# Attention of a macaron block: written out without loops, in another order, with the load of a pair in eight transfers

## The chip, the cores and the metric

The kernel runs on one core of a Trainium2 chip. The metric is the time of one execution on the device in microseconds (us), the median of several. A profiled execution gives the trace from which all rows below are read.

## The reference

A block of two feed-forward halves around causal attention, in float32, on x of shape (2, 2048, 256):

```
x = x + 0.5 * ffn(layernorm(x))            # 256 -> 1024 -> 1024 -> 256, weights +-1, relu
x = x + attention(layernorm(x))            # 16 heads of 16, 2048 keys, causal softmax, w_o, b_o
x = x + 0.5 * ffn(layernorm(x))
```

## The kernel before

The work stands in three stages. The first makes layer norm, the first feed-forward and the projections, chunk by chunk of 512 tokens (8 chunks), and writes Q and K (each as a high and a low float16 part, `qk_scr`) and V (`v_scr`) to DRAM. The second is the attention, which the change touches. The third normalizes the contexts, projects them, adds them and makes the second feed-forward.

The attention goes over 16 pairs of heads (8 pairs in each of 2 sequences). A pair's Q and K lie in one of two buffers (`qk_buf`), with every head's 16 rows four times below each other (high and low parts in the combinations that are to be multiplied). Over this the work of a pair has two halves:

- The row maxima. A "unit" (t, r) multiplies the 128 queries of tile t with up to 512 keys of chunk r for both heads (`pe_item`, L571; on the diagonal four small matmuls add the mask, L576) into one of two pairs of banks, `ffn_acc` and `ffn_tr`, in turns. VectorE reduces it to maxima (`dve_item`, L591). There are 40 units in a pair: tile t has t // 4 + 1 of them. After the last unit of a chunk VectorE makes the chunk's maxima (L594 to L600); a "turn" transposes them on TensorE (L580), VectorE copies the result to `m_row` (L604), and SyncE carries it as extra rows into the query buffer (`sp_rows`, L610), where the score product subtracts it. A unit or a turn waits until VectorE is done with the item before the last one, as each has one of the two banks.
- The scores. 20 steps (2, 4, 6 and 8 for the four chunks of 512 queries), each with four slots: 128 keys by up to 512 queries of one head. TensorE makes a slot's scores transposed, with four matmuls of 32 columns (`scores`, L1227), into one of three PSUM banks; ScalarE takes the exponential (L1187) into `probs`; on the diagonal GpSimd masks it (L1140); three steps later TensorE multiplies the step's four slots with V (`products`, L1248), and at a chunk's end ScalarE evacuates the context (L1176) and SyncE stores it (L1092).

Scores and products of a pair and maxima of the next run side by side on TensorE, in an order written out by hand. A pair has 80 points (4 for each step), and `PV_POINTS` says for each step behind which of its slots the products come, `OWN_POINTS` and `AHEAD_POINTS` behind which point each item of the maxima comes. Of a pair's maxima the first `LEAD` = 21 units are done ahead, while the pair before has its scores; the others in the pair's own time. The order ahead of the first pair is spread over the end of the first stage and the start of the attention. `TURN_DELAY` puts a turn some units behind its chunk's last unit.

SyncE issues the transfers in order: in each pair the rows of the third chunk's turn, then the load of the next pair (`load_pair`, L304 to L306: 16 transfers of 16 rows for Q and K, and one for V), the stores of the contexts and the other turns' rows. TensorE waits for the load at the start of step `LOAD_STEP` = 9 (`load_wait`).

Two pairs make a "body". The first body (pairs 0 and 1) and the last (14 and 15) are written out; the six between them are one hardware loop on each engine, with waits on values in registers. One exponential in a body has another bank than the rotation of three would give it.

In the last pair TensorE makes the first output projection behind step 14, when VectorE has normalized the first contexts. VectorE comes to that after its last maxima.

Of the kernel before, what the change touches and what calls it, by code (L numbers as in the profile page):

```python
# [28 lines left out]
P = 128  # L29
# [4 lines left out]
CH = 512  # L34
# [15 lines left out]
BODY_PAIRS = 2  # L50
BODIES = BATCH * PAIRS // BODY_PAIRS
# [4 lines left out]
LEAD = 21  # L56
# [193 lines left out]
def build(nc, x, w_q, w_k, w_v, w_o, b_o, k0, k1, k2, s0, s1, s2, out):  # L250
# [8 lines left out]
    with ExitStack() as top:  # L259
# [241 lines left out]
        def with_turns(lo, hi):  # L501

            seq = []
            for n in range(lo, hi):
                seq.append(units[n])
                seq += [("turn", i) for i in range(QCH - 1) if last_unit[i] + TURN_DELAY[i] == n]
            return seq

        AHEAD = with_turns(0, LEAD)
        OWN = with_turns(LEAD, UNITS) + [("turn", QCH - 1)]  # L510
        assert len(AHEAD) == len(AHEAD_POINTS) and len(OWN) == len(OWN_POINTS)
        assert len(AHEAD) + len(OWN) == S_USES and S_USES % 2 == 0
# [17 lines left out]
        def schedule(u, last):  # L530

            plan = [[] for _ in range(4 * STEPS)]
            work = [(u, x) for x in OWN] + [(1 - u, x) for x in AHEAD]
            for use, ((buf, x), point) in enumerate(zip(work, OWN_POINTS + AHEAD_POINTS)):
                if buf == u or not last:
                    plan[point].append((buf, x, use))
            return plan

        def diagonal(s):
            return chunk_of[s] * TPC <= step_slots(s)[0][0]  # L540

        body_steps = [(u, s) for u in range(BODY_PAIRS) for s in range(STEPS)]
        LOAD_STEP = AHEAD_POINTS[0] // 4
        OUT_PROJ_STEP = STEPS - 6
        EXPS, NSTEP = 4 * len(body_steps), len(body_steps)

        def bank(k):

            return 1 if k == EXPS - 1 else k % ST_BANKS

        def bank_free(k):

            return next(n for n in range(k - 1, k - EXPS, -1) if bank(n % EXPS) == bank(k)) + 1
# [68 lines left out]
        with ExitStack() as st:  # L622
# [352 lines left out]
            def _(pe):  # L975
# [82 lines left out]
                pe.wait_ge(qk_in[0], 256)  # L1058
# [21 lines left out]
        with ExitStack() as st:  # L1080
# [8 lines left out]
            def _(sp):  # L1089
# [5 lines left out]
                def body(it, last):  # L1095
                    for u in range(BODY_PAIRS):
                        pair = it * BODY_PAIRS + u
                        base = pair * S_USES + len(AHEAD)
                        turns = [(b, x[1], use) for step in schedule(u, last and u == 1) for b, x, use in step if x[0] == "turn"]
                        order = [turns[0], "load", 0, 1, turns[1]] + turns[2:3] + [2] + turns[3:4] + [3]  # L1100
                        for x in order:
                            if x == "load":
                                wait(sp, se.pv_done, pair * STEPS)
                                if last and u == 1:
                                    load_ctx(sp, 0, 0)
                                else:
                                    load_pair(sp, 1 - u, pair + 1)
                                continue
                            if last and u == 1 and x == QCH - 2:
                                wait(sp, sc.ctx_n, 1)  # L1110
                                load_ctx(sp, 0, 1)
                            if isinstance(x, int):
                                store(pair, pair * QCH + x, x)
                            else:
                                sp_rows(sp, x[0], x[1], base + x[2])

# [3 lines left out]
                body(0, False)  # L1120
                with sp.Fori(1, BODIES - 1) as it:
                    body(it, False)
                body(BODIES - 1, True)
# [3 lines left out]
            @block.gpsimd  # L1127
            def _(pool):
                def body(it):
                    for g, (u, s) in enumerate(body_steps):  # L1130
                        if not diagonal(s):
                            continue
                        i = chunk_of[s]
                        for par in range(2):
                            kb, _, c0 = step_slots(s)[2 * par]
                            w = (kb - TPC * i + 1) * P - c0
                            pool.wait_ge(se.exp_done, it * EXPS + 4 * g + 2 * par + 2)
                            pool.sem_inc(se.gate_pool, 1)
                            view = probs[:, g % P_SLOTS, 2 * par:2 * par + 2, c0:c0 + w]
                            nc.gpsimd.affine_select(out=view, in_=view, compare_op=ALU.is_ge, fill=0.0,  # L1140
                                                    base=c0 - (kb - TPC * i) * P, pattern=[[0, 2], [1, w]],
                                                    channel_multiplier=-1).then_inc(se.mask_done, 1)

                with pool.Fori(0, BODIES - 1) as it:
                    body(it)
                body(BODIES - 1)

            @block.vector
            def _(dve):
                for n in range(len(EARLY), len(AHEAD)):  # L1150
                    dve_early(n)

                def body(it, last):
                    for u in range(BODY_PAIRS):
                        pair = it * BODY_PAIRS + u
                        for step in schedule(u, last and u == 1):
                            for buf, x, use in step:
                                i = x[1] if x[0] == "turn" else x[1] // TPC
                                owner = pair if buf == u else pair + 1
                                dve_item(buf, x, pair * S_USES + len(AHEAD) + use, (len(AHEAD) + use) % 2, owner * QCH + i)  # L1160

                with dve.Fori(0, BODIES - 1) as it:
                    body(it, False)
                body(BODIES - 1, True)

            @block.scalar
            def _(act):
                ends = [g + PV_LAG for g, (u, s) in enumerate(body_steps) if s + 1 == STEPS or chunk_of[s + 1] != chunk_of[s]]

                def body(it, first=False, last=False):  # L1170
                    def evacuate(n, body=0):

                        stored = BODY_PAIRS * QCH * 8
                        wait(act, se.pv_done, it * NSTEP + (body * NSTEP + ends[n] - PV_LAG + 1))
                        wait(act, ctx_st[n % 2], it * stored + (body * stored + n // 2 * 16))
                        nc.scalar.activation(ctx_out[:, n % 2, :], ctx_ps[:, :], ACT.Copy).then_inc(se.ctx_done, 1)  # L1176

                    for g, (u, s) in enumerate(body_steps):
                        for j, (kb, h, c0) in enumerate(step_slots(s)):
                            k = 4 * g + j  # L1180
                            if first and k == 4 * (P_SLOTS - 1):
                                act.wait_ge(sa.qk_st, NCH * 128)
                                act.wait_ge(sa.v_st, NCH * 64)
                            if j == 0:
                                wait(act, se.pv_done, it * NSTEP + (g - P_SLOTS + 1))
                            wait(act, se.st_ready, it * EXPS + k + 1)
                            nc.scalar.activation(probs[:, g % P_SLOTS, j, c0:CH], st_ps[bank(k)][:, c0:CH], ACT.Exp,  # L1187
                                                 scale=exp_scale[:, 0:1]).then_inc(se.exp_done, 1)
                            if j == PV_POINTS[s] and g in ends:
                                evacuate(ends.index(g))  # L1190
                            if j == PV_POINTS[s] and g + NSTEP in ends and not first:
                                evacuate(ends.index(g + NSTEP), -1)
                    if last:
                        act_ln_sqrt(ln3, 0)
                        for n, g in enumerate(ends):
                            if g >= NSTEP:
                                evacuate(n)
# [245 lines left out]
```

## Time and profile before

| | |
|---|---|
| median of 3 runs | 1677.49 us (1674.79 to 1678.34) |
| the profiled execution | 1676.74 us, its span 1675.0 us |
| granted clock of TensorE, mean of the span | 0.984 |
| TensorE (PE) busy | 1611.7 us, 96% |
| VectorE (DVE) busy | 1146.3 us, 68% |
| ScalarE (ACT) busy | 950.0 us, 57% |
| attention stage | first scores at 461.95 us, last at 1288.9 us |

Busy time is the union of an engine's instructions; a matmul's end is modelled, so a busy TensorE is not one at its peak. PEld is TensorE's load of weights, SPq the issue of transfers by SyncE. A row of a stretch gives its start and end, its length, the busy us (and instructions) of PE, PEld, DVE, ACT and POOL, the granted clock, the busy share of the DMA engines and their GB/s. The granted clock is a share of 2.4 GHz: 0.50 is the lower of its two levels, 1.2 GHz.

### The profile page before, as it was taken

The numbers are of one execution on the slowest core, as the hardware profiler recorded it, in microseconds if no ns is written. First come the engines' busy times: TensorE is split into PE (matmuls) and PEld (weight loads), VectorE is DVE, ScalarE is ACT, GpSimd is POOL, SyncE is SP. The second block draws the span as 40 slices with busy tenths as digits, with TensorE's granted clock in tenths as the row PEclk, the third lists the DMA queues.
The fourth block names the chain that finished last, engine by engine and source line by source line (L and its number), as shares of the span: only waits on it lengthen the run. The fifth ranks groups of instructions, "written<-read, shape, count | busy, mean of one in ns | idle before, by whom it ended". The sixth has DMA issues, their size and how long they took to land.

```text
span 1675.0 us, 40078 instructions
## 1 busy us (share of the span) xinstructions
PE 1611.7 (96%) x14224; PEld 730.4 (44%) x14224; DVE 1146.3 (68%) x1747; ACT 950.0 (57%) x1704; POOL 159.7 (10%) x320
## 2 busy tenths in 40 slices
PE   7999999999999998999999989999997899999998
PEld 3555555554533333333333323333332455555554
DVE  6534554355588887887878878788987556666632
ACT  3222332322289998898988979889997222222211
POOL 4200000000011110111111111111111000000000
PEclk9999999999989999999999999999999899999999
DMA  5011103110232111221122211222212111113000
GB/s 173 1 51 50 50 0 88 50 50 0 70 83 65 48 40 52 65 59 41 45 55 65 59 37 45 58 65 59 64 43 100 51 51 51 50 50 113 13 13 13
DMA packets 115791, 89.43 MB, mean 53 GB/s; under 512 B 76080, under 2 KB 95152, under 8 KB 115632
## 3 DMA queue, kind: packets, MB, share of 16 engines
q1 hardware_dynamic: 115632, 87.20, 18.0%
q8 instruction: 114, 1.87, 0.5%
q14 instruction: 45, 0.37, 0.1%
HBM read 49.15 MB, written 37.75 MB: 52 GB/s over the span
## 4 chain that ended last, share of the span: by engine, by line
PE 91%; ACT 3%; issue 2%; DVE 2%; DMA 1%; SPq 0%; DVEq 0%; ACTq 0%
PE ffn_mm L403 26%; PE ffn_mm L1227 17%; PE ffn_mm L1248 14%; PE ffn_mm L389 7%; PE ffn_acc L419 7%; PE ffn_acc L571 5%; PE ffn_tr L571 5%; PE ffn_mm L670 3%; ACT probs L1187 2%; PE ffn_acc L682 2%; PE ffn_acc L491 1%; PE ffn_tr L376 1%; PE ffn_tr L576 1%; DVE qk L1308 1%; DMA qk<-ctx_scr 1%
## 5 line engine op out<-in xcount | busy, mean ns | idle before, releaser
L1187 ACT ACTIVATE probs<-ffn_mm,exp_scale 128x512 f32<-128x512 f32 (+3 forms) x1280 | 706.5, 643 | 100.2 <-PE ffn_mm L1227 94.9
L1227 PE MATMUL ffn_mm<-qk 66*32 66x512 f16 (+7 forms) x5120 | 415.9, 360 | 26.0 <-issue 20.6
L591 DVE TENSOR_REDUCE m_part<-ffn_acc 128x2 f32<-128x1024 f32 (+1 forms) x314 | 351.2, 1118 | 78.7 <-PE ffn_acc L571 45.1
L403 PE MATMUL ffn_mm<-ffn_h1h,w 128*128 128x512 f16 x1024 | 388.2, 379 | 0.0
L403 PE MATMUL ffn_mm<-ffn_h1l,w 128*128 128x512 f16 x1024 | 388.1, 379 | 0.0
L591 DVE TENSOR_REDUCE m_part<-ffn_tr 128x2 f32<-128x1024 f32 (+3 forms) x326 | 328.0, 1006 | 30.2 <-PE ffn_tr L576 15.5
L1248 PE MATMUL ffn_mm<-probs,v 128*32 128x512 f32 (+3 forms) x2560 | 308.8, 540 | 3.3 <-POOL probs L1140 0.8
L449 ACT ACTIVATE ffn_h2h<-ffn_mm 128x512 f16<-128x512 f32 x128 | 76.6, 598 | 300.2 <-PE ffn_mm L403 299.1
L1227 PEld LDWEIGHTS ffn_mm<-qk 66*32 66x32 f16 (+1 forms) x5120 | 132.0, 94 | 255.2 <-ACT probs L1187 137.5
L456 DVE SCALAR_TENSOR_TENSOR ffn_h2l<-ffn_mm,ffn_h2h 128x512 f16<-128x512 f32 x128 | 86.5, 687 | 191.9 <-ACT ffn_h2h L449 191.9
L1140 POOL TENSOR_SCALAR_AFFINE_SELECT probs<-probs 128x256 f32<-128x256 f32 (+1 forms) x256 | 109.4, 428 | 739.5 <-ACT probs L1187 739.4
L449 ACT ACTIVATE ffn_h1h<-ffn_mm 128x512 f16<-128x512 f32 x128 | 76.4, 598 | 135.9 <-PE ffn_mm L389 135.7
L403 PEld LDWEIGHTS ffn_mm<-ffn_h1l,w 128*128 128x128 f16 x1024 | 100.2, 98 | 117.3
L403 PEld LDWEIGHTS ffn_mm<-ffn_h1h,w 128*128 128x128 f16 x1024 | 100.2, 98 | 117.2 <-issue 0.7
L571 PE MATMUL ffn_acc<-qk 64*128 64x512 f16 (+1 forms) x628 | 118.2, 372 | 3.2 <-DVE m_part L591 2.4
L571 PE MATMUL ffn_tr<-qk 64*128 64x512 f16 (+3 forms) x652 | 114.9, 347 | 0.4
L419 PE MATMUL ffn_acc<-w,ffn_h2h 128*128 128x256 f16 x512 | 113.8, 273 | 0.3 <-DVE ffn_h2l L456 0.3
L419 PE MATMUL ffn_acc<-w,ffn_h2l 128*128 128x256 f16 x512 | 113.7, 273 | 0.0
L456 DVE SCALAR_TENSOR_TENSOR ffn_h1l<-ffn_mm,ffn_h1h 128x512 f16<-128x512 f32 x128 | 88.4, 692 | 33.1 <-ACT ffn_h1h L449 32.7
L389 PE MATMUL ffn_mm<-ffn_xh,w 128*128 128x512 f16 x256 | 99.6, 389 | 4.9 <-DVE ffn_xl L435 4.9
L389 PE MATMUL ffn_mm<-ffn_xl,w 128*128 128x512 f16 x256 | 99.5, 389 | 0.0
L1248 PEld LDWEIGHTS ffn_mm<-probs,v 128*32 128x32 f32 x2560 | 74.3, 110 | 34.5 <-ACT ctx_out L1176 8.2
(104 smaller groups left out, 1089.8 us busy)
## 6 DMA issues: line engine op xcount, KB each, us to landing
qk<-qk_scr SPq DMA_DIRECT2D x256, 64.0 KB, 2.6
ctx_scr<-ctx_out SPq DMA_DIRECT2D x64, 256.0 KB, 2.8
qk<-ctx_scr SPq DMA_DIRECT2D x64, 256.0 KB
v_scr<-v_pad SPq DMA_DIRECT2D x32, 256.0 KB, 2.9
v<-v_scr SPq DMA_DIRECT2D x16, 512.0 KB, 4.5
x_res<-L_attn_x SPq DMA_DIRECT2D x8, 512.0 KB, 3.9
qk_scr<-qk_hi SPq DMA_DIRECT2D x32, 128.0 KB, 1.8
qk_scr<-qk_lo SPq DMA_DIRECT2D x32, 128.0 KB, 1.8
```

The costliest lines, as they stand in the source:

```text
L389: ins = nc.tensor.matmul(f.mm[:, m % 4, :], w0[:, kt, m * P:(m + 1) * P], part[:, kt, :], start=(kt == 0 and part is f.xh), stop=(kt == DT ...
L403: ins = nc.tensor.matmul(f.mm[:, m % 4, :], w1[:, kt, m * P:(m + 1) * P], part[:, kt, :], start=(kt == 0 and part is f.h1h), stop=(kt == H ...
L419: ins = nc.tensor.matmul(f.acc[:, t // 2, t % 2 * D:(t % 2 + 1) * D], part[:, kt, t * P:(t + 1) * P], w2[:, kt, :], start=(kt == 0 and par ...
L449: nc.scalar.activation(dst[:, m, :], f.mm[:, m % 4, :], ACT.Relu).then_inc(hi, 1)
L456: nc.vector.scalar_tensor_tensor(out=dst[:, m, :], in0=f.mm[:, m % 4, :], scalar=0.0, in1=src[:, m, :], op0=ALU.max, op1=ALU.subtract).the ...
L571: ins = nc.tensor.matmul(s_ps[slot][:, h, 0:w], q_part(u, h, HEAD_ROWS[h], slice(t * P, (t + 1) * P)), k_part(u, h, HEAD_ROWS[h], slice(r ...
L591: nc.vector.tensor_reduce(m_part[u][:, t, :, r], s_ps[slot][:, :, 0:w], AX.X, ALU.max).then_inc(sb.s_done, 1)
L670: ins = nc.tensor.matmul(f.mm[:, j, :], w_t[:, j // DT, kt, j % DT * P:(j % DT + 1) * P], src[:, kt, :], start=(kt == 0), stop=(kt == DT - 1))
L1140: nc.gpsimd.affine_select(out=view, in_=view, compare_op=ALU.is_ge, fill=0.0, base=c0 - (kb - TPC * i) * P, pattern=[[0, 2], [1, w]], chan ...
L1187: nc.scalar.activation(probs[:, g % P_SLOTS, j, c0:CH], st_ps[bank(k)][:, c0:CH], ACT.Exp, scale=exp_scale[:, 0:1]).then_inc(se.exp_done, 1)
L1227: ins = nc.tensor.matmul(st_ps[bank(k)][c:c + 32, c0:CH], k_part(u, h, rows, slice(kb * P + c, kb * P + c + 32)), q_part(u, h, rows, slice ...
L1248: ins = nc.tensor.matmul(ctx_ps[row:row + 32, c0:CH], v_buf[u][:, kb, h * 32:(h + 1) * 32], probs[:, g % P_SLOTS, j, c0:CH], start=start, ...
```

## The change

All loops of the attention are written out: 16 pairs on every engine, with constants in all waits. The order is another: 24 units ahead instead of 21, the fourth chunk's turn three units later (in the time of the next pair's units), new points for products and for the items of the maxima, now given in half points (an even number stands ahead of the products at that point, an odd one behind). More of the units stand directly behind each other. The load of the next pair comes on SyncE behind the rows of the third chunk's turn, as before, and has eight transfers of 32 rows for Q and K instead of sixteen of 16 rows, with the same bytes. The scale of the exponential, before a per-partition operand in SBUF, is read into a register once. TensorE's wait for a load is at the first unit of the pair loaded.

```diff
-LEAD = 21
+LEAD = 24
-PV_POINTS = (3, 1, 2, 1, 1, 0, 2, 1, 2, 1, 3, 2, 2, 1, 1, 0, 1, 2, 2, 2)
-TURN_DELAY = (2, 7, 3)
-OWN_POINTS = (1, 2, 3, 8, 9, 12, 13, 15, 15, 16, 19, 21, 22, 25, 27, 28, 29, 31, 33, 34, 39)
-AHEAD_POINTS = (39, 41, 41, 44, 46, 47, 51, 52, 52, 54, 56, 57, 59, 62, 63, 66, 68, 68, 71, 73, 75, 77, 77)
+PV_POINTS = (1, 1, 2, 1, 2, 1, 3, 2, 3, 2, 2, 0, 1, 0, 1, 0, 2, 2, 3, 1)
+TURN_DELAY = (2, 7, 4, 3)
+ITEM_POINTS = (5, 5, 14, 20, 22, 24, 24, 28, 32, 37, 41, 48, 49, 55, 55, 61, 67, 73, 73, 76, 77, 78, 78, 85,
+              89, 94, 95, 102, 102, 107, 111, 118, 119, 126, 129, 129, 138, 138, 143, 145, 145, 152, 152, 159)
...
         def load_pair(sp, u, pair):
             for h in range(2):
-                for g in range(4):
-                    rows = slice(h * 64 + g * DK, h * 64 + (g + 1) * DK)
-                    src = bass.ds(pair * 2 * DK + h * DK, DK)
-                    sp.dma_start(q_part(u, h, rows, slice(0, SEQ)), qk_scr[g // 2, 0, src, :]).then_inc(qk_in[u], 16)
-                    sp.dma_start(k_part(u, h, rows, slice(0, SEQ)), qk_scr[g % 2, 1, src, :]).then_inc(qk_in[u], 16)
+                src = bass.ds(pair * 2 * DK + h * DK, DK)
+                for g in range(2):
+                    rows = slice(h * 64 + g * 2 * DK, h * 64 + (g + 1) * 2 * DK)
+                    sp.dma_start(q_part(u, h, rows, slice(0, SEQ)),
+                                 qk_scr[g, 0, src, :].unsqueeze(0).broadcast_to([2, DK, SEQ])).then_inc(qk_in[u], 16)
+                    sp.dma_start(k_part(u, h, rows, slice(0, SEQ)), qk_scr[:, 1, src, :]).then_inc(qk_in[u], 16)
...
         def bank(k):
-            return 1 if k == EXPS - 1 else k % ST_BANKS
+            return k % ST_BANKS
...
+                            for _, owner, x, use in items(pair, s, j) if s < STEPS else ():
+                                if x[0] == "turn":
+                                    sp_rows(sp, owner % 2, x[1], use)
+                                if x == ("turn", 2):
+                                    wait(sp, se.pv_done, pair * STEPS)
+                                    if last:
+                                        load_ctx(sp, 0, 0)
+                                    else:
+                                        load_pair(sp, 1 - pair % 2, pair + 1)
...
-                            nc.scalar.activation(probs[:, g % P_SLOTS, j, c0:CH], st_ps[bank(k)][:, c0:CH], ACT.Exp,
-                                                 scale=exp_scale[:, 0:1]).then_inc(se.exp_done, 1)
+                scale_now = act.alloc_register("exp_scale")
+                act.reg_load(scale_now, exp_scale[0:1, 0:1].bitcast(U32))
...
+                        nc.scalar.activation(probs[:, g % P_SLOTS, j, c0:CH], st_ps[bank(k)][:, c0:CH], ACT.Exp,
+                                             scale=scale_now).then_inc(se.exp_done, 1)
...
-                body(0, first=True)
-                with pe.Fori(1, BODIES - 1) as it:
-                    body(it)
-                body(BODIES - 1, last=True)
+                def max_pass(pair, s, j, after):
+                    for late, owner, x, use in items(pair, s, j):
+                        if late != after:
+                            continue
+                        if owner != pair and x == units[0]:
+                            load_wait(owner % 2, owner // 2)
+                        pe_item(owner % 2, x, use % 2, use - 1, owner * QCH + x[1] + 1 if x[0] == "turn" else None)
+                for g in range(ALL_STEPS):
+                    pair, s = divmod(g, STEPS)
+                    for j in range(4):
+                        scores(g, j)
+                        max_pass(pair, s, j, 0)
+                        if j == PV_POINTS[s] and g >= PV_LAG:
+                            products(g - PV_LAG)
+                        max_pass(pair, s, j, 1)
```

The loops of VectorE, GpSimd and SyncE are written out in the same way.

## Rows read from the trace of the kernel before

**Rows 1.** Stretches of 100 us, one straight and one looped.

```profile
500.00:600.00 100.00, 98.31 (x1266) 35.49 (x1262) 87.31 (x113) 91.60 (x169) 13.43 (x32) 1.00 0.20 55
600.00:700.00 100.00, 95.23 (x1183) 33.44 (x1177) 82.30 (x104) 86.11 (x160) 12.88 (x31) 0.97 0.21 56
```

**Rows 2.** Timeline of SyncE, rows of the ahead turn: start, us, what, count.

```profile
512.71 1.26 SPq L610 DMA_DIRECT2D qk<-m_row  x2
...
561.96 1.29 SPq L610 DMA_DIRECT2D qk<-m_row  x2
...
612.42 1.30 SPq L610 DMA_DIRECT2D qk<-m_row  x2
...
661.77 1.30 SPq L610 DMA_DIRECT2D qk<-m_row  x2
...
718.50 1.30 SPq L610 DMA_DIRECT2D qk<-m_row  x2
...
1237.61 1.26 SPq L610 DMA_DIRECT2D qk<-m_row  x2
```

**Rows 3.** Chain of waits, 660 to 670 us: start, us, what.

```profile
664.11 3.58 issue
```

**Rows 4.** Stretches behind a jump back, columns as in rows 1.

```profile
663.50:668.00 4.50, 0.31 (x4) 0.14 (x8) 0.54 (x1) 0.37 (x1) 0.41 (x1) 0.96 0.04 8
668.00:673.00 5.00, 5.00 (x31) 0.83 (x24) 2.36 (x2) 2.65 (x4) 1.03 (x2) 0.50 0.02 3
673.00:678.00 5.00, 5.00 (x68) 2.28 (x64) 4.02 (x6) 3.54 (x8) 0.81 (x2) 0.85 0.01 3
```

**Rows 5.** Timeline, the load in the first looped pair, and TensorE.

```profile
574.77 0.36 SPq L304 DMA_DIRECT2D qk<-qk_scr  x1
...
582.88 0.37 SPq L305 DMA_DIRECT2D qk<-qk_scr  x1
...
587.35 0.62 PE L1227 MATMUL ffn_mm<-qk 66*32 66x512 f16 x8 [1.08 <-ACT probs L1187]
```

**Rows 6.** DMA issues of the page: count, size, median us to landing.

```profile
qk<-qk_scr SPq DMA_DIRECT2D x256, 64.0 KB, 2.6
```

**Rows 7.** Timeline of TensorE: scores, a unit, scores.

```profile
509.98 0.62 PE L1227 MATMUL ffn_mm<-qk 66*32 66x512 f16 x8
510.53 0.39 PE L571 MATMUL ffn_acc<-qk 64*128 64x512 f16 x2
510.85 0.35 PE L1227 MATMUL ffn_mm<-qk 66*32 66x384 f16 x4
```

**Rows 8.** Timeline of ScalarE: an evacuation, seven exponentials, an evacuation.

```profile
521.06 0.59 ACT L1176 ACTIVATE ctx_out<-ffn_mm 128x512 f32<-128x512 f32 x1
521.53 4.17 ACT L1187 ACTIVATE probs<-ffn_mm,exp_scale 128x512 f32<-128x512 f32 x7
525.53 0.66 ACT L1176 ACTIVATE ctx_out<-ffn_mm 128x512 f32<-128x512 f32 x1
```

**Rows 9.** Timeline at the start of the attention.

```profile
461.79 1.23 DVE L591 TENSOR_REDUCE m_part<-ffn_acc 128x2 f32<-128x1024 f32 x1 [0.39 <-PE ffn_acc L571]
...
461.95 0.62 PE L1227 MATMUL ffn_mm<-qk 66*32 66x512 f16 x8
```

**Rows 10.** Timeline of ScalarE, copies with and without a scale operand.

```profile
454.84 0.69 ACT L698 ACTIVATE qk_hi<-ffn_mm,qk_scale 128x512 f16<-128x512 f32 x1 [2.17 <-PE ffn_mm L670]
...
457.15 0.60 ACT L706 ACTIVATE v_pad<-ffn_acc 128x512 f32<-128x512 f32 x1 [1.62 <-PE ffn_acc L682]
```

**Rows 11.** Timeline of the end of the attention.

```profile
1263.70 0.28 DVE L604 CAST m_row<-ffn_acc 16x128 f16<-16x128 f32 x1 [0.40 <-PE ffn_acc L580]
...
1301.44 1.97 PE L376 MATMUL ffn_tr<-ident,ln_xn 128*128 128x128 f32 x8 [9.13 <-DVE ln_xn L368]
```

**Rows 12.** Timeline: rows of the fourth chunk, and its first scores.

```profile
539.20 1.28 SPq L610 DMA_DIRECT2D qk<-m_row  x2
...
544.10 0.83 PE L1227 MATMUL ffn_mm<-qk 66*32 66x512 f16 x12
```

More of the change, by code:

```diff
@@ L1093, in store @@
                                  ctx_out[:, i % 2, :]).then_inc(ctx_st[i % 2], 16)
[L1095 to L1115, printed above, removed]
                 sp_rows(sp, 0, 1, AHEAD.index(("turn", 1)))
@@ L1119, in _ @@
                 sp.wait_ge(sa.v_st, NCH * 64)
[L1120 to L1123, printed above, removed]
+                for pair in range(ALL_PAIRS):
+                    last = pair == ALL_PAIRS - 1
+                    for s in range(STEPS + (PV_LAG if last else 0)):
+                        g = pair * STEPS + s
+                        for j in range(4):
[8 more added lines that the diff above has]
+                                        load_pair(sp, 1 - pair % 2, pair + 1)
+                            if j == PV_POINTS[s % STEPS] and g in ends:
+                                n = ends.index(g)
+                                if last and n == len(ends) - 2:
+                                    wait(sp, sc.ctx_n, 1)
+                                    load_ctx(sp, 0, 1)
+                                store(n // QCH, n, n % QCH)
                 for sem in ctx_st:
@@ L1128, in _ @@
             def _(pool):
[L1129 to L1144, printed above, removed]
-                    body(it)
-                body(BODIES - 1)
+                for g in range(ALL_STEPS):
+                    s = g % STEPS
+                    if not diagonal(s):
+                        continue
+                    i = chunk_of[s]
+                    for par in range(2):
+                        kb, _, c0 = step_slots(s)[2 * par]
+                        w = (kb - TPC * i + 1) * P - c0
+                        pool.wait_ge(se.exp_done, 4 * g + 2 * par + 2)
+                        pool.sem_inc(se.gate_pool, 1)
+                        view = probs[:, g % P_SLOTS, 2 * par:2 * par + 2, c0:c0 + w]
+                        nc.gpsimd.affine_select(out=view, in_=view, compare_op=ALU.is_ge, fill=0.0,
+                                                base=c0 - (kb - TPC * i) * P, pattern=[[0, 2], [1, w]],
+                                                channel_multiplier=-1).then_inc(se.mask_done, 1)
             @block.vector
@@ L1162, in _ @@
-                with dve.Fori(0, BODIES - 1) as it:
-                    body(it, False)
-                body(BODIES - 1, True)
+                for pair in range(ALL_PAIRS):
+                    for s in range(STEPS):
+                        for j in range(4):
+                            for _, owner, x, use in items(pair, s, j):
+                                i = x[1] if x[0] == "turn" else x[1] // TPC
+                                dve_item(owner % 2, x, use, use % 2, owner * QCH + i)
@@ L1199, in _, with evacuate @@
[L1199 to L1202 removed]
+                scale_now = act.alloc_register("exp_scale")
+                act.reg_load(scale_now, exp_scale[0:1, 0:1].bitcast(U32))
+                def evacuate(n):
+                    wait(act, se.pv_done, ends[n] - PV_LAG + 1)
+                    wait(act, ctx_st[n % 2], n // 2 * 16)
+                    nc.scalar.activation(ctx_out[:, n % 2, :], ctx_ps[:, :], ACT.Copy).then_inc(se.ctx_done, 1)
@@ L1275, in _, with scores @@
-                body(0, first=True)
-                with pe.Fori(1, BODIES - 1) as it:
-                    body(it)
-                body(BODIES - 1, last=True)
+                def scores(g, j):
+                    pair, s = divmod(g, STEPS)
+                    i = chunk_of[s]
+                    kb, h, c0 = step_slots(s)[j]
+                    k = 4 * g + j
+                    if j == 0 and s == first_step[i]:
+                        wait(pe, se.rows_in, (pair * QCH + i + 1) * 32)
+                    wait(pe, se.exp_done, bank_free(k))
+                    rows = ALL_ROWS[h]
+                    for c in range(0, P, 32):
+                        ins = nc.tensor.matmul(st_ps[bank(k)][c:c + 32, c0:CH], k_part(pair % 2, h, rows, slice(kb * P + c, kb * P + c + 32)),
+                                               q_part(pair % 2, h, rows, slice(i * CH + c0, (i + 1) * CH)), start=True, stop=True,
+                                               tile_position=(0, c))
+                    ins.then_inc(se.st_ready, 1)
@@ L1281, in build @@
+                for g in range(ALL_STEPS - PV_LAG, ALL_STEPS):
+                    products(g)
         with ExitStack() as st:
```

179 lines of the change are left out of this document (64 added, 115 removed).

## The prediction

> **What bounds the kernel now.** I read the table of stretches first, to see which engine is full in the attention stage and at which clock; then SyncE's own timeline, where the row transfers of one turn recur once in each pair of heads and so serve as a clock of the pairs; then the chain of waits where that clock is irregular; and last TensorE's and ScalarE's timelines, for the price of one switch and of one exponential.
>
> The stretches show TensorE busy 98.3% where the code is straight (500 to 600 us), against 91.6% for ScalarE and 87.3% for VectorE; in the looped part TensorE falls to 95.2% [rows 1]. So in a straight pair TensorE sets the pace, and ScalarE and VectorE have a little room.
>
> The row transfers of the ahead turn of the second chunk start at 512.71 and 561.96 in the straight first body: a pair takes 49.25 us. In the loop they start at 612.42 and 661.77, one body inside: 49.35 us, the same. The next comes at 718.50: 56.73 us. The reader is to see that only every second pair is long, the one that holds the branch back [rows 2]. The chain of waits has there a piece of "issue" of 3.58 us, in which nothing released TensorE [rows 3]; I count five such pieces in the stage (3.2 to 3.9 us), one for each jump back. TensorE is busy 0.31 of 4.50 us there, and afterwards its granted clock is 0.50 for 5 us and 0.85 for 5 more, that is the 1.2 GHz level before it is back at 2.4 [rows 4]. So a jump back costs the stall and then slow work.
>
> **The change, part by part.**
>
> *Loops written out.* From 612.42 to 1237.61 lie 12 pairs with five jumps and the exit: 625.19 us, less 12 x 49.35 = 592.20, is 33.0 us (6.6 for each jump) [rows 2]. This goes if straight code runs as in the first body. Every wait then compares with a constant and no register moves are left; nothing else of these instructions changes in number. Bounds: 33.0 gained, or stalls kept (a rival below).
>
> *The load of a pair.* Before, 16 transfers of 16 rows: in the first looped pair they are issued from 574.77 to 582.88, and TensorE resumes only at 587.35, after 1.08 us of idleness, where its line stands behind the load's semaphore [rows 5]. The row names ScalarE as releaser, but its exponential before had begun in time; the load landed last. That is why 561.96 to 612.42 is 50.46 us, 1.2 more than a straight pair [rows 2]. In the other pairs the last issue is some 3.5 us ahead of the wait, with 2.6 us to landing [rows 6], so the load is hidden, but narrowly. Now 8 transfers carry the same bytes: at about 0.5 us an issue (8.1 us over 15 steps [rows 5]) SyncE is done some 4 us earlier, and it begins earlier, as the third chunk's turn stands at point 11 in place of 13. TensorE's wait for it stays in step 9, from ahead of its first scores to behind them. So 1.2 us is gained, once, and no more; a larger transfer could land a microsecond later within that new margin of 4 us. Behind it SyncE has stores of contexts, which wait for ScalarE's evacuations anyway.
>
> *The new order.* TensorE switches between the unit products (64 rows by 128 columns) and the scores or products in tiles of 32 columns. One set of four score matmuls of 512 columns takes 0.216 to 0.225 us. From 509.98, two sets would end the slot at 510.43; the unit begins at 510.53. It needs 0.216, and the next scores begin at 510.85 in place of 510.75 [rows 7]. So one run of units costs 0.10 to 0.11 on each side, 0.21 us together; two units back to back cost about 0.02 between them, if VectorE has freed the bank. I laid both orders out by hand from the points: before, one pair has 35 entries into unit runs and 35 exits; after, 27 and 27, because eight more units stand directly behind another. That saves 8 x 0.21 - 8 x 0.02 = 1.5 us; together with a little for the banks' rotation, which now is plain, I take 1.6 us a pair. TensorE's other work stays: 80 score sets, 20 steps of products, 40 units, 4 turns.
>
> What could eat this: two units in a row fill both banks, and the third waits for VectorE's 1.23 us reduction of the first [rows 9]. VectorE's work is some 43 us a pair (87.3% of 49.3 [rows 1]), against a new pair of 47.7: 90% full. I walked the new order with these prices. The tightest place is the last step of a pair and the first two of the next (three units of the last tile, then three full ones): the fourth unit finds its bank free about 0.1 us ahead, and the third chunk's turn likewise. So no stall there by this sum, but nothing to spare; bounds 0 to 1.6 us a pair.
>
> *The exponential's scale from a register.* Seven exponentials take the 4.00 us from 521.53 to the evacuation at 525.53, 0.571 us each; the evacuation at 521.06, of the same 512 columns and with a constant scale, is followed after 0.47 [rows 8]. That it is the operand and not the function is shown by two copies of 512 columns: 0.69 us with a per-partition scale, 0.60 with none [rows 10]. So an exponential should cost 0.09 less: 80 x 0.094 = 7.5 us of ScalarE a pair. ScalarE does not set the pace [rows 1], so directly this is worth nothing; it is the cover of the new order, in which 37 scores directly follow scores where 28 did before. Without it a step with one unit is 4 x 0.571 = 2.28 us on ScalarE against some 2.16 on TensorE, more where an evacuation falls in. No row has a register scale; bounds 0 and 0.094 us, and I take the constant's price, which is nearest since either is a scalar in the instruction. The one read of the register lies where ScalarE idles before the first exponential.
>
> The Trainium skill, "ScalarE: Activation LUTs", section "What ACT_TABLE_LOAD costs", says that each pointer operand adds about 93 ns to an ACTIVATE over immediates. The trace agrees with 0.09; the page says nothing of a register.
>
> *Start.* Three more units (the tile 11) are done before the first scores at 461.95 [rows 9]. They are a chain with VectorE at up to 1.23 us each: 3.5 us later. The last pair has three units fewer before its last turn: 3 units and their edges, 1.0 us back. Net 2.5 us lost; bounds 0 (all given back in the first pair, which had them at once anyway) and 4 (TensorE's slow start lasts longer).
>
> *End.* The last turn's copy is at 1263.70, and TensorE idles 9.13 us up to 1301.44, behind VectorE's normalization and the load of contexts [rows 11]. This chain of 37.7 us begins with that turn and is not changed, so what counts is when that turn comes; ScalarE's faster exponentials behind it, in the last pair, only lengthen TensorE's idleness.
>
> **The sum.** 15 pairs lie ahead of the last one. The profiled execution took 1676.74 (span 1675.0 and 1.74 around it): - 33.0 (jumps) - 1.2 (load) - 15 x 1.6 = 24.0 (order) + 2.5 (start) = 1621.0. It lay 0.75 below the median of 1677.49, so 1621.8, and I say 1622.
>
> **The rivals.**
>
> *A, forecast:* 1622, own range 1612 to 1634 (per pair 1.0 to 2.2 us saved). Chance 0.52.
>
> *B, the denser order gives nothing:* full banks or late rows give back the 1.6 us. For it: VectorE at 90%; and the fourth chunk's rows, issued at 539.20, take 1.3 us to issue and, as a bound, a load's 2.6 to land [rows 6], and are needed at 544.10 [rows 12], a slack of 1.0 us or more that the tighter steps behind them (two units more before the same scores) make smaller. Against: the walk above. 1621.8 + 24 = 1646. Chance 0.20.
>
> *C, more than counted:* TensorE's uncovered 1.7% [rows 1], 0.8 us a pair, are short waits for exponentials and evacuations, and go with faster ones: 15 x 0.8 = 12.5 less, 1609. For it: ScalarE would have 20% of room. Against: the runs of scores are longer. Chance 0.15.
>
> *D, a register scale costs what the pointer did:* ScalarE limits steps with one unit and an evacuation; a microsecond a pair (0.1 in one such step, 0.9 where an evacuation of 0.47 comes in): 1637. Chance 0.10.
>
> *E, slower:* straight code stalls on its own instructions as the jumps did. With one stall of 6.6 us at each of 14 pair changes instead of five it would be 9 x 6.6 = 59 more, not 33 less: 1676.7 + 59.4 - 1.2 - 24.0 + 2.5, about 1714. It turns slower from 8 to 9 such stalls on. Against: the first body and the last are straight already, and 49.25 us a pair has no such piece [rows 2]. Chance 0.03.
> The Trainium skill, "Runtime: NRT & Kernel Launch", section "Instruction fetch mechanics", has prefetch purely sequential and broken by a taken branch; by that rule straight code does not stall and E is out, and the trace agrees as far as the straight first body goes.
>
> **How the numbers follow.** The prediction is A's. B to the high side and C to the low side are too likely to leave out: 1602 to 1648, which also takes in D and the bounds of start and order, and leaves out E and a mixture beyond B. A measurement of this kernel can tell about 0.2%, 3.4 us. All but E are faster: 0.96; E 0.03; within 0.2% 0.01.
>
> **What would show it.** No piece of "issue" over 1 us in the stage, a granted clock of 1.00 from the second pair to the last. Row transfers of one turn 47.2 to 48.2 us apart, all alike. Exponentials of 512 columns 0.48 us apart in a row and 0.60 long. SyncE's load in 8 issues over 4 us, TensorE not waiting behind it. First scores 3.5 us later than 461.95. It would be wrong if TensorE's reason for idling inside a pair became VectorE's reductions or the rows, or if pairs still took 49.3 us.

## The result, and the profile after

The changed kernel takes 1826.97 us (median of 4 runs, 1821.68 to 1827.18), the one before 1676.40 beside it (4 runs, 1674.79 to 1678.34): a ratio of 1.089, 95% interval 1.0866 to 1.0914. It is 150.6 us slower where I forecast 55 faster, far outside my range.

The page of the changed kernel, its second section (busy tenths in 40 slices, the granted clock, the share of the 16 DMA engines) and lines of its last section:

```profile
span 1825.2 us, 35902 instructions
...
PE   7999999999697779777977887788779699999999
...
PEclk9999999999798899889988998898889899999999
DMA  5011122001301110111011101110112211111100
...
qk<-qk_scr SPq DMA_DIRECT2D x128, 128.0 KB
...
v<-v_scr SPq DMA_DIRECT2D x16, 512.0 KB, 18.9
```

In the attention (slices 11 to 32) TensorE is at seven or eight tenths in most slices, and the granted clock dips again and again. The load of Q and K has 128 issues of 128 KB, as meant [rows 6]; the load of V behind it, which was not touched, lands 18.9 us after its issue.

SyncE's timeline shows the rows of the ahead turn, which served as the clock of the pairs in [rows 2], and the load of [rows 5].

```profile
523.95 1.26 SPq L609 DMA_DIRECT2D qk<-m_row  x2
...
536.83 0.65 SPq L303 DMA_DIRECT2D qk<-qk_scr  x1
...
542.00 2.61 SPq L305 DMA_DIRECT2D qk<-qk_scr  x1
...
586.14 1.26 SPq L609 DMA_DIRECT2D qk<-m_row  x2
...
647.89 1.60 SPq L609 DMA_DIRECT2D qk<-m_row  x2
```

A pair takes 62.2 and 61.8 us, where it took 49.25. The load has eight issues, as forecast, but they come 0.74 us apart where I had counted 0.5, so the last one starts 5.2 us behind the first. TensorE's timeline in the same pair:

```profile
548.47 0.55 PE L1199 MATMUL ffn_mm<-qk 66*32 66x512 f16 x4
562.00 0.29 PE L570 MATMUL ffn_acc<-qk 64*128 64x128 f16 x2 [12.98 <-DMA qk<-qk_scr]
```

And the list of waits (us in total, times, longest) and the chain that ended last (start, us, what):

```profile
PE ffn_acc L570 <- DMA qk<-qk_scr: 182.9, 15, 13.1
```

```profile
542.00 19.71 DMA qk<-qk_scr
561.71 0.29 issue
562.00 0.29 PE ffn_acc L570 x2
```

The last of the eight transfers is issued at 542.00 and lands at 561.71; the first unit of the loaded pair, which needs it from 549.0 on, starts at 562.00. So it goes in each of the 15 pairs that have a load, 12.2 us on the average. The last rows to read are stretches (columns as in [rows 1]): 100 us, one wait, and the work behind it.

```profile
500.00:600.00 100.00, 86.56 (x1100) 31.59 (x1098) 75.83 (x100) 68.05 (x145) 11.67 (x28) 0.91 0.12 36
...
553.00:560.00 7.00, 0.00 (x0) 0.00 (x0) 0.00 (x0) 0.00 (x0) 0.00 (x0) 0.50 0.13 51
562.00:567.00 5.00, 5.00 (x47) 1.81 (x47) 2.36 (x4) 1.42 (x3) 0.00 (x0) 0.59 0.29 104
```

During the wait nothing runs but the load: the DMA share is 0.13 of 16 engines, that is 2.1 engines, at 51 GB/s. The eight transfers of 128 KB are 1.05 MB; at 51 GB/s they take 20.6 us. The load is carried by two engines. And the first 5 us behind the wait run at a granted clock of 0.59, mostly the 1.2 GHz level.

### The profile page after: what moved, and what is told of

It is laid out like the page before. It is cut to its first block, busy times and chain, and to the rows that moved or that the text cites. A ratio compares the mean times of both kernels' runs of the same rounds, so it can differ in the third digit from the quotient of the medians.

```text
span 1825.2 us, 35902 instructions
## 1 busy us (share of the span) xinstructions
PE 1596.5 (87%) x14224; PEld 736.0 (40%) x14224; DVE 1147.1 (63%) x1747; ACT 849.9 (47%) x1704; POOL 160.1 (9%) x320
## 4 chain that ended last, share of the span: by engine, by line
PE 72%; DMA 17%; SPq 6%; DVE 3%; ACT 2%; issue 1%; ACTq 0%; DVEq 0%
PE ffn_mm L403 24%; DMA qk<-qk_scr 16%; PE ffn_mm L1199 10%; PE ffn_mm L1219 9%; PE ffn_acc L419 6%; PE ffn_mm L389 6%; PE ffn_acc L570 4%; PE ffn_mm L669 3%; PE ffn_tr L570 3%; SPq L303 2%; PE ffn_acc L681 2%; SPq L305 2%; PE ffn_acc L491 1%; PE ffn_tr L376 1%; ACT probs L1170 1%; DMA qk<-ctx_scr 1%
## 5 line engine op out<-in xcount | busy, mean ns | idle before, releaser
L1170 ACT ACTIVATE probs<-ffn_mm 128x512 f32<-128x512 f32 (+3 forms) x1280 | 607.4, 542 | 349.0 <-PE ffn_mm L1199 339.9
L590 DVE TENSOR_REDUCE m_part<-ffn_acc 128x2 f32<-128x1024 f32 (+2 forms) x345 | 367.9, 1066 | 245.1 <-PE ffn_acc L575 203.3
L1199 PE MATMUL ffn_mm<-qk 66*32 66x512 f16 (+7 forms) x5120 | 391.5, 362 | 2.3 <-ACT probs L1170 1.7
L590 DVE TENSOR_REDUCE m_part<-ffn_tr 128x2 f32<-128x1024 f32 (+3 forms) x295 | 310.6, 1053 | 21.0 <-PE ffn_tr L575 11.2
L1219 PE MATMUL ffn_mm<-probs,v 128*32 128x512 f32 (+3 forms) x2560 | 314.9, 551 | 0.9 <-POOL probs L1133 0.8
L570 PE MATMUL ffn_acc<-qk 64*128 64x512 f16 (+2 forms) x690 | 128.0, 365 | 189.1 <-DMA qk<-qk_scr 182.9
L1199 PEld LDWEIGHTS ffn_mm<-qk 66*32 66x32 f16 (+1 forms) x5120 | 122.5, 95 | 218.6 <-ACT probs L1170 103.8
L570 PEld LDWEIGHTS ffn_acc<-qk 64*128 64x128 f16 x690 | 36.2, 93 | 328.7 <-issue 325.4
L570 PE MATMUL ffn_tr<-qk 64*128 64x512 f16 (+3 forms) x590 | 108.3, 359 | 2.8 <-DVE m_part L590 0.5
## 6 DMA issues: line engine op xcount, KB each, us to landing
v<-v_scr SPq DMA_DIRECT2D x16, 512.0 KB, 18.9
```

Source lines behind the costliest of these rows:

```text
L570: ins = nc.tensor.matmul(s_ps[slot][:, h, 0:w], q_part(u, h, HEAD_ROWS[h], slice(t * P, (t + 1) * P)), k_part(u, h, HEAD_ROWS[h], slice(r ...
L590: nc.vector.tensor_reduce(m_part[u][:, t, :, r], s_ps[slot][:, :, 0:w], AX.X, ALU.max).then_inc(sb.s_done, 1)
L1199: ins = nc.tensor.matmul(st_ps[bank(k)][c:c + 32, c0:CH], k_part(pair % 2, h, rows, slice(kb * P + c, kb * P + c + 32)), q_part(pair % 2, ...
L1219: ins = nc.tensor.matmul(ctx_ps[row:row + 32, c0:CH], v_buf[pair % 2][:, kb, h * 32:(h + 1) * 32], probs[:, g % P_SLOTS, j, c0:CH], start= ...
```

## The experiments

The theory after these rows: each of the new transfers runs on only two DMA engines, because its source has a dimension of two (two copies of Q's 16 rows, two matrices of K) ahead of the 16 rows. The Trainium skill, "DMA: Bandwidth & Descriptors", section "Why a DMA increments its semaphore by 16 and not by 1", says that a DMA takes the largest number of engines up to 16 that divides the sizes of the slowest dimensions of both its sides; its section "Rules for kernel authors" names a leading broadcast of c copies as confined to at most c engines. By that rule the load has 2 engines; the trace agrees (0.13 x 16 = 2.1). The rivals: larger transfers are slow whatever their shape, or the load merely sits badly in the new order.

**e1: the old load in the new kernel.**

```diff
-                for g in range(2):
-                    rows = slice(h * 64 + g * 2 * DK, h * 64 + (g + 1) * 2 * DK)
-                    ... two transfers of 32 rows
+                for g in range(4):
+                    rows = slice(h * 64 + g * DK, h * 64 + (g + 1) * DK)
+                    ... two transfers of 16 rows
```

> The changed kernel with the load of before: sixteen transfers of 16 rows, all else as changed. Theory 1 (a transfer whose slowest dimension has size 2 runs on two DMA engines only, and nothing else is wrong with the change): the load lands within 2 to 5 us of its last issue, TensorE does not wait for it, the starts of the pairs are 47.0 to 47.7 us apart, and the time is 1610 to 1625 us. Theory 2 (the new order or the written-out code makes the load late, whatever its shape): TensorE still waits some 13 us for it in each pair and the time stays above 1750 us.

**e2: eight transfers of 32 rows, with the 16 rows as slowest dimension.** The rows of the two halves are interleaved, alike in Q and in K.

```diff
-    qk_scr[g, 0, src, :].unsqueeze(0).broadcast_to([2, DK, SEQ])
+    qk_scr[g, 0, src, :].unsqueeze(1).broadcast_to([DK, 2, SEQ])
...
-    qk_scr[:, 1, src, :]
+    qk_scr[:, 1, src, :].rearrange("g d n -> d g n")
```

> The changed kernel with the same eight transfers of 32 rows and the same bytes, but the 16 rows as the slowest dimension of the source and the two copies or parts inside it. Theory 1 (slowest dimension): mean overlap of the packets of a load rises from 2 to 6 or more, the load lands within 5 us of its last issue, and the time is within 3 us of that with sixteen transfers, 1610 to 1625 us. Theory 2 (a transfer of 32 rows or 128 KB is itself slow): the wait of 13 us a pair stays, 1800 us or more.

**e3: the kernel before with the changed load alone** (the load's lines as in the diff of the change).

> The kernel before with the changed load alone. Theory 1: the load takes 22 to 24 us from its first issue in place of 11 to 12; it starts some 10.5 us into a pair and TensorE wants it 22.4 us into it, so it waits 11 to 13 us in each of 15 pairs, and works a while at the lower clock: 180 to 210 us more, 1855 to 1890 us. Theory 2 (the change's order makes the load late, not its shape): 1670 to 1690 us.

**e4: only the loops written out:** the old order, the old load, the old scale. Two small things stay as in the change: the banks of the exponentials rotate without the exception, and TensorE waits for a load ahead of the first unit.

```diff
-                with pe.Fori(1, BODIES - 1) as it:
-                    body(it)
+                for g in range(ALL_STEPS):
...
 LEAD = 21
-TURN_DELAY = (2, 7, 3)
+TURN_DELAY = (2, 7, 3, 0)
```

> Loops written out alone: the order and the points of before, sixteen transfers, the per-partition scale. The sum of the prediction: five jumps back gone, 33.0 us, and 1.2 us of the late load stays or goes: 1640 to 1645 us, with pairs 49.2 to 49.4 us apart. Rival (straight code stalls on its instructions): pieces of issue over 1 us remain and the time is above 1660 us.

Measured, all four beside the same runs of the kernel before (1676.76):

| kernel | us (lowest to highest) | ratio, 95% interval |
|---|---|---|
| e1 | 1614.08 (1611.86 to 1614.44) | 0.9625, 0.9609 to 0.9641 |
| e2 | 1615.22 (1610.29 to 1615.73) | 0.9623, 0.9603 to 0.9643 |
| e3 | 1898.09 (1895.75 to 1902.74) | 1.1334, 1.1309 to 1.1358 |
| e4 | 1638.47 (1637.13 to 1639.83) | 0.9775, 0.9758 to 0.9791 |

The changed kernel with the load of before (e1) is 63 us faster than the kernel before, and 213 faster than with its own load. e2 settles what about the load is at fault: same number of transfers, same bytes, same place, other order of the dimensions. The load of e2, on SyncE's timeline, in the list of DMA issues, and as stretches (650 us of the attention; 5 us of the load):

```profile
524.42 0.62 SPq L303 DMA_DIRECT2D qk<-qk_scr  x1
...
528.91 1.16 SPq L305 DMA_DIRECT2D qk<-qk_scr  x1
...
558.91 1.26 SPq L610 DMA_DIRECT2D qk<-m_row  x2
...
606.27 1.63 SPq L610 DMA_DIRECT2D qk<-m_row  x2
```

```profile
qk<-qk_scr SPq DMA_DIRECT2D x128, 128.0 KB, 2.9
```

```profile
500.00:1150.00 650.00, 645.94 (x8608) 242.30 (x8604) 596.01 (x766) 539.28 (x1154) 91.11 (x220) 1.00 0.20 58
526.00:531.00 5.00, 4.90 (x80) 1.82 (x71) 4.80 (x6) 4.13 (x12) 1.63 (x4) 1.00 0.61 187
```

0.61 x 16 is 9.8 engines, the median transfer lands 2.9 us after its issue, TensorE is busy 99.4% of 650 us at full clock, and a pair takes 47.36 us. "Larger transfers are slow" falls. Sixteen transfers or eight is no difference that can be measured (e1 against e2): both are done before TensorE asks. e3 shows the same wait in the old kernel, with a slower clock on top; it came 8 us above what I had expected. Its wait (us in total, times, longest):

```profile
PE ffn_mm L1228 <- DMA qk<-qk_scr: 195.1, 15, 13.9
```

**e8, e9, e10: how many engines?** The changed kernel with the sixteen transfers of e1, their source's 16 rows read as (a b) with b, of size 2, 4 or 8, in front. This permutes the rows within a transfer, alike in Q and K.

```diff
-    qk_scr[g // 2, 0, src, :]
+    qk_scr[g // 2, 0, src, :].rearrange("(a b) n -> b a n", b=2)
```

> The changed kernel with sixteen transfers of 16 rows, 64 KB each, as before, but their rows permuted alike for Q and K so that the slowest dimension of the source has size 2 (source 2 x 8 rows). Theory 1 (the size of the slowest dimension sets the number of DMA engines): as slow as the changed kernel, 1815 to 1840 us, overlap of packets 2. Rival (it is the zero stride of the copies, or the two distant parts of the scratch, or 32 rows in one transfer): none of these is here, so 1612 to 1617 us as with plain rows.

> The same with a slowest dimension of 4. Theory 1: four DMA engines, so the 45.6 us of packets of a load take 11.4 us and not 22.8; first issue 8.3 us into a pair, TensorE wants the load 19.9 us into it: lands 1 to 3 us late, 1630 to 1660 us. Rival: 1612 to 1617 us.

> The changed kernel with sixteen transfers of 16 rows and a slowest dimension of 8 in the source. Theory 1 (the number of DMA engines is the size of the slowest dimension): up to eight engines, the packets of a load need at least 5.7 us, less than the 10 us in which SyncE issues them, so the load is hidden again: 1612 to 1618 us. Rival (any slowest dimension under 16, or any permuted source, is slow by a mechanism of its own): above 1660 us.

Measured: e8 1822.64 (1821.69 to 1824.53), e9 1694.09 (1692.28 to 1698.88), both beside 1676.08; e10 1657.56 (1653.27 to 1661.94) beside 1676.30. For e8, e9 and e10, TensorE's wait for the load and a stretch in it:

```profile
PE ffn_acc L569 <- DMA qk<-qk_scr: 181.7, 15, 13.0
```

```profile
553.00:560.00 7.00, 0.00 (x0) 0.00 (x0) 0.00 (x0) 0.00 (x0) 0.00 (x0) 0.50 0.13 51
```

```profile
PE ffn_acc L569 <- DMA qk<-qk_scr: 50.3, 15, 4.4
```

```profile
532.00:537.00 5.00, 4.92 (x60) 1.74 (x64) 4.57 (x5) 3.55 (x7) 0.41 (x1) 1.00 0.25 95
```

```profile
PE ffn_acc L569 <- DMA qk<-qk_scr: 25.9, 14, 2.6
```

```profile
534.00:538.00 4.00, 3.31 (x44) 1.09 (x40) 3.78 (x6) 3.70 (x8) 0.00 (x0) 1.00 0.33 93
```

A slowest dimension of 2 gives the time of the changed kernel (1822.6 against 1827.0) with small transfers and no broadcast: the share is 0.13, two engines. With 4 it is 0.25, four engines at 95 GB/s. Both agree with the rule of the Trainium skill quoted above. But the times of e9 and e10 missed my expectations, which had the load 1 to 3 us late in e9 and hidden in e10. In e9 1.05 MB at 95 GB/s take 11 us, about as long as the 12 there are from the first issue to the use, and its sixteen issues are slow too; of the 80 us above e1, 50.3 are waits, and the clock fell to 0.50 at every one of the 15, which I take for the rest. In e10 the share is only 0.33 (5.3 engines), and TensorE still waits. SyncE's timeline in e10, first and last issue of one load:

```profile
525.12 0.73 SPq L303 DMA_DIRECT2D qk<-qk_scr  x1
...
536.35 0.66 SPq L304 DMA_DIRECT2D qk<-qk_scr  x1
```

The same in e1:

```profile
523.54 0.39 SPq L303 DMA_DIRECT2D qk<-qk_scr  x1
...
531.39 0.42 SPq L304 DMA_DIRECT2D qk<-qk_scr  x1
```

An issue of the permuted source takes 0.66 us instead of 0.42, sixteen of them 11.9 us instead of 8.3, and the step that needs the load comes at about 537.3. So a second theory: in e10 it is the issues, not the engines.

**e11: sixteen transfers with three dimensions in the source, but 16 slowest.** e2's transfers, each cut into two halves of 1024 columns.

```diff
+                    for c in (slice(0, SEQ // 2), slice(SEQ // 2, SEQ)):
-    qk_scr[g, 0, src, :].unsqueeze(1).broadcast_to([DK, 2, SEQ])
+    qk_scr[g, 0, src, c].unsqueeze(1).broadcast_to([DK, 2, SEQ // 2])
```

> The changed kernel with the eight transfers of 32 rows of e2 (16 rows as the slowest dimension), each cut into two halves of 1024 columns: sixteen transfers, three dimensions in the source as in e10, slowest dimension 16 as in e1. Nothing is left out. It tells apart why e10 (slowest dimension 8, sixteen transfers) took 1657.6 and not 1614. If the longer issue of a source with three dimensions is the cause (0.66 to 0.70 us each in e10, 0.42 in e1), the sixteen issues last some 11 us here too, the last one starts just ahead of the step that needs the load, TensorE waits for it by 1 us or more a pair, and the time is 1635 to 1660. If the number of DMA engines is the cause, the same issues are harmless here, because each transfer lands within some 3 us, and the time is 1612 to 1620; then the DMA share in the load stays above 0.4 (over 6 of the 16 engines).

Measured: 1623.77 (1621.33 to 1625.31) beside 1677.78, ratio 0.9682 (0.9669 to 0.9696). Its waits, TensorE's timeline at one of them, and the stretch behind it:

```profile
PE ffn_acc L572 <- DMA qk<-qk_scr: 8.5, 12, 1.2
```

```profile
581.17 0.23 PE L572 MATMUL ffn_acc<-qk 64*128 64x128 f16 x2 [0.61 <-DMA qk<-qk_scr]
```

```profile
582.00:587.00 5.00, 5.00 (x73) 1.89 (x69) 4.32 (x8) 3.40 (x7) 0.41 (x1) 1.00 0.56 153
```

And for e10 a wait and what follows it:

```profile
539.43 0.29 PE L569 MATMUL ffn_acc<-qk 64*128 64x128 f16 x2 [2.12 <-DMA qk<-qk_scr]
```

```profile
539.50:544.50 5.00, 5.00 (x41) 1.63 (x42) 2.35 (x4) 1.17 (x3) 0.00 (x0) 0.50 0.63 164
```

The time lies between what the two theories expected. The share in the load was not the one expected of sixteen engines either: 0.38 from 527 to 531 us, under 0.4, since the issues pace the transfers. The longer issues do make TensorE wait, 0.7 us a time (8.5 us of the 9.7 that e11 lies above e1), on transfers that land in 2.3 us. In e10 the issues are a little longer still (0.70 us apart, against 0.64 here) and the last transfer takes 2.8 us to land; the wait shown is 2.1 us.

The cost does not grow in proportion, because the granted clock may fall. In e11 it fell at none of the 12 waits for the load (0.3 to 1.2 us), in e9 at all 15 (2.7 to 4.4 us), in e10 (1.6 to 2.6 us) at nine of 14. The row above follows the first of those nine, with the longest slow stretch, some 7 us; the others have some 3. In the other five the clock stayed at 1.00, as here:

```profile
1093.43 0.23 PE L569 MATMUL ffn_acc<-qk 64*128 64x128 f16 x2 [1.98 <-DMA qk<-qk_scr]
```

```profile
1093.43:1098.43 5.00, 5.00 (x71) 1.98 (x73) 3.94 (x9) 2.83 (x6) 0.00 (x0) 1.00 0.48 143
```

So between 1.6 and 2.6 us the length of the wait does not tell whether the clock falls; what does was not tested. The nine slow stretches last 34 us in all and, at half the clock, lose about 17 us; with the 26 us of waits that makes the 43 us by which e10 lies above e1.

How many engines carried e10's transfers, the shares can't show. But the trace has the start and the length of every packet, so those under way at once can be counted. With a slowest dimension of 2 (e8, 551 to 560 us) exactly two are under way for 8.1 of the 9 us, with 4 (e9, 533 to 538) exactly four for 4.4 of the 5. With 8 (e10, 526 to 538) eight are under way for 2.1 of the 12 us and more than eight for only 0.2; with 16 (e11, 522 to 532) more than eight for 2.6 of the 10 us, up to 16 and over. So e10's transfers had eight engines, as theory 1 has it, and what remains for its wait is the issues.

**e6 and e7: what the order and the scale are worth alone.** e6 is e2 with the pointer scale, e7 is e4 with the register scale.

```diff
-    scale=scale_now).then_inc(se.exp_done, 1)
+    scale=exp_scale[:, 0:1]).then_inc(se.exp_done, 1)
```

> The changed kernel with the mended load of eight transfers (rows as the slowest dimension) and the per-partition scale of before: exponentials of 512 columns 0.571 us apart in place of 0.477. If the faster exponential is the cover that the new order needs: TensorE waits for ScalarE in the steps with one unit and at evacuations, about 1 us a pair, 1625 to 1635 us. If ScalarE is not needed: 1613 to 1618 us.

> Written-out code with the order of before, sixteen transfers, and the scale in a register. If the pair's 1.66 us (49.02 to 47.36) come from the order's fewer switches: within 0 to 0.5 us a pair of the same with the pointer scale, 1630 to 1639 us. If they come from the faster exponential: near the changed order, 1612 to 1620 us.

Measured, beside 1676.08: e6 1637.99 (1636.78 to 1640.70), e7 1631.22 (1630.72 to 1631.82). With e4 and e2 that makes a square, all with a load that works and without loops:

| | pointer scale | register scale |
|---|---|---|
| old order | 1638.5, pair 49.02 | 1631.2, pair 48.57 |
| new order | 1638.0, pair 48.96 | 1615.2, pair 47.36 |

The pairs in it are read as before, from the rows of the ahead turn; here e4, e7 and e6:

```profile
561.90 1.29 SPq L607 DMA_DIRECT2D qk<-m_row  x2
...
610.92 1.26 SPq L607 DMA_DIRECT2D qk<-m_row  x2
```

```profile
559.23 1.29 SPq L607 DMA_DIRECT2D qk<-m_row  x2
...
607.80 1.26 SPq L607 DMA_DIRECT2D qk<-m_row  x2
```

```profile
563.02 1.26 SPq L610 DMA_DIRECT2D qk<-m_row  x2
...
611.98 1.63 SPq L610 DMA_DIRECT2D qk<-m_row  x2
```

The new order alone gives 0.5 us, which can't be told from nothing; the register alone 7.3; both together 23.3. Why e6 gains nothing is in its list of waits, and in that of e2:

```profile
PEld ffn_mm L1198 <- ACT probs L1169: 179.5, 538, 0.9
```

```profile
PEld ffn_mm L1200 <- ACT probs L1171: 103.9, 330, 0.8
```

In e6 TensorE's weight loads for the scores wait 538 times for an exponential to free a bank, in e2 330 times. The longer runs of scores need ScalarE to keep up, and at the pointer's price it does not: 603.87 us busy of 650 in e6, 539.28 in e2.

## Why the prediction was wrong, point by point

**The step that failed** is "The load of a pair": "Now 8 transfers carry the same bytes", so only the issues counted, and "a larger transfer could land a microsecond later within that new margin of 4 us". The margin was there; the transfer landed some 17 us later (19.7 us after the last issue, where [rows 6] have 2.6), because two DMA engines carried the load. None of my rivals held it: the only one slower than before, E, was about instructions. The cost is 1827.0 - 1615.2 = 211.8 us (the changed kernel against e2), 14.1 for each of 15 loads: 182.9 are TensorE's waits, and the other 29 fit the slow clock behind them (0.59 over 5 us loses 2 us a time).

The rate of an engine could have been had from the rows. [Rows 1] have 55 GB/s at a share of 0.20, that is 17 GB/s for each busy engine; 1.05 MB over two engines would take 31 us, against some 12 us from the first issue to the first use. That it would be two engines no row of before shows; the rule of the Trainium skill quoted above gives it. I counted issues and bytes, and never asked over how many engines a transfer is spread; the "microsecond later" had no row under it.

The issues of this term were mis-sized too. I took 0.5 us for each and had SyncE done some 4 us earlier; in e2 the eight take 5.65 us (from 524.42 to 530.07), in e1 the sixteen 8.3, so it is 2.6 us earlier.

**The rest of the sum** is tested by e1 and e2, the change with a load that works: 1614 and 1615, against my 1622.

- *Jumps:* - 33.0 and - 1.2 forecast, - 38.3 measured (e4). In e4 every pair takes 49.02 us, where the straight pair of before took 49.25 and the looped 49.35; 14 x 0.33 = 4.6 us cover the difference. Why a pair of the old body is longer even without a jump in it was not tested; the rotation of the banks, which e4 has plain, is one candidate. There is no piece of "issue" above 0.35 us in the stage of e2, so rival E is out.
- *Order:* I gave it 1.6 us a pair and the exponential nothing but cover. With the cover, the order brings 48.57 - 47.36 = 1.21 (e7 to e2), and the faster exponential by itself 49.02 - 48.57 = 0.45 (e4 to e7). That the sum of 1.66 is what I had forecast is luck: two errors cancel. The 0.45 is rival C's mechanism, priced at 0.8. The order's 0.4 too much has its likely place in "no stall there by this sum": in e2 the second of two units in a row has to wait for VectorE.

```profile
560.42 0.95 DVE L591 TENSOR_REDUCE m_part<-ffn_tr 128x2 f32<-128x768 f32 x1
561.07 0.39 PE L571 MATMUL ffn_acc<-qk 64*128 64x512 f16 x2
561.51 0.39 PE L571 MATMUL ffn_tr<-qk 64*128 64x512 f16 x2
```

  VectorE is done with `ffn_tr` at 561.37, and the second unit starts 0.44 us after the first, where I had counted 0.24. Two more such places in the pair (576.38 and 601.06) have 0.48 and 0.35. Together that is 0.55 us, enough for the 0.4; no run tests it alone.
- *Cover:* that the new order needs the faster exponential was right, but rival D put its absence at 1 us a pair. It is 48.96 - 47.36 = 1.60: without it all of the order's gain is gone.
- *The register scale* came out at the price that I had taken from a constant. Three exponentials and an evacuation on ScalarE's timeline in e2:

```profile
520.65 1.57 ACT L1171 ACTIVATE probs<-ffn_mm 128x512 f32<-128x512 f32 x3 [0.32 <-PE ffn_mm L1200]
522.09 0.62 ACT L1159 ACTIVATE ctx_out<-ffn_mm 128x512 f32<-128x512 f32 x1
```

  They take 1.44 / 3 = 0.48 us each, against 0.571 in [rows 8]: the forecast 0.09 less.
- *Start:* the first scores begin at 465.95 in e2, 4.0 us later than in [rows 9], forecast 3.5. By the medians, e4 to e2 is 23.3 where 15 x 1.66 = 24.9 come from the pairs: net 1.6 lost at the ends, forecast 2.5.
- *Rival B*, that full banks give back all of the 1.6 us, is out: VectorE is busy for 596.01 us of 650 in e2, 92%, and TensorE for 99.4%. Its mechanism is there in the three places above.

## What to carry to other kernels

Cost a transfer by the DMA engines that it runs on, not by its bytes and issues alone: keep the dimension of 16, here the rows, slowest in the source, and put a broadcast or a pair of matrices behind it. (The order of the destination was not varied.) Merging transfers paid nothing here, since the smaller ones were already hidden, and put 212 us at risk; look at the DMA share during a transfer (0.13 was two engines, 0.25 four). When two edits lean on each other, as an order of the work and the speed of the engine that drains it, measure the square: here one alone gave 0.5 us, the other 7.3, both 23.3. The best version found is the change with the load of before, or with the 16 rows in front: 1614 to 1615 us.

## What the runs showed of the hardware

- A DMA whose source has two as its slowest dimension moved 51 GB/s at a share of 0.13 of the 16 engines, whether with 32 rows or 16 in it; with four 95 GB/s at 0.25; with 16 up to 187 GB/s at 0.61. Counted by packets under way at once, the four sizes 2, 4, 8 and 16 had two, four, up to eight and up to 16 engines. The V load issued behind such a load, which had taken 4.7 us to land in e2, took 18.9.
- An issue on SyncE took 0.42 us for a source of 16 whole rows and 0.59 to 0.70 with three dimensions in the source. At 16 issues a load, the kernel with the longer ones took 9.7 us more (e11 against e1), 8.5 of them waits for the load.
- Idleness of TensorE has a price that jumps. Waits of 0.3 to 1.2 us left the granted clock at 1.00 (12 of 12, e11); with 1.6 to 2.6 us it fell to 0.50, the 1.2 GHz level, at nine of 14 (e10); with 2.7 to 4.4 us at all 15 (e9).
- An exponential of 512 columns with its scale in a register took 0.48 us from one start to the next, with a pointer 0.571; an evacuation of as many columns with a constant scale took 0.47 [rows 8]. An exponential with a constant scale was not run.
